# Attention block on eight cores: the sum of a section's first two probability tiles moved from GpSimd's adder to two DMAs

## Chip, cores and metric

The kernel runs on all 8 cores of one Trainium2 chip, each core on its own two images of the batch of 16. The time is the device time of the slowest core, in microseconds (us).

## What is computed

For each image x of 256 channels and 1024 positions: a group norm over 8 groups, three projections to q, k and v, attention with 8 heads of 32 channels over all 1024 positions, an output projection and the residual.

```python
xn = group_norm(x, gn_scale, gn_bias)                       # 16 x 256 x 1024
q, k, v = wq @ xn + bq, wk @ xn + bk, wv @ xn + bv          # 8 heads of 32 channels each
attn = softmax(q^T k / sqrt(32))                            # 1024 x 1024 per head, f32
out = x + wo @ (attn @ v) + bo
```

## The kernel before

Each image is one "body" of 32 steps. A step T handles one tile of 128 keys against 512 queries for 4 heads. Eight steps, all keys for one group of 4 heads and one half of the queries, are a section; there are four sections in a body and eight in the whole, called section 0 to section 7 here. m is a tile's number in its section, 0 to 7.

The engines follow orders that are written out by hand, and wait for each other by semaphores:

- TensorE (PE) writes a step's scores into `st` (L808), then multiplies the probabilities of two steps ago with v into `po` (L821), and then fills the jobs that the tables FIRST_JOBS and SECOND_JOBS put at this step: projections (`q`, `k`, `v`, L749 and L690), `norm` (L775) and `bound` (L780) for a bound on the scores, `sums` (the softmax denominators, L721) and `out` (output projection, L690). The jobs take the two PSUM banks `pj` in turn, so that a job can be filled only when the job two before it has been drained.
- ScalarE (ACT) turns `st` into `probs` by exp, one instruction for 2 heads (L430), two for a tile. `probs` is a ring of 5 tiles; before a slot is written again, the tile in it must have been used by PE and have been added up.
- VectorE (DVE) drains the jobs, in program order, and adds the probability tiles of a section up in `acc_v` (L630): tiles 2 to 6, one addition of 128x2048 per step, each a step after its exp. The first of them adds tile 2 to `acc_g`.
- GpSimd (POOL) makes `acc_g`, the sum of tiles 0 and 1, in two halves of 128x1024 (L353).
- `sums` multiplies `acc_v` and tile 7 with a column of ones, at the third step (m = 2) of the next section. It needs all five of DVE's additions.
- SyncE (SP) issues all DMAs: inputs, outputs, and the "stacking" copies of the rounded projections, `part_h` and `part_l`, into `qs` and `ks`.

What the change touches are these waits of the later users of the sum:

```python
if i == 0:
    dve.wait_ge(added_g, GPS_ADDED * (S + 1))      # DVE's first addition of a section
...
if m < GPS_TILES:
    act.wait_ge(added_g, GPS_ADDED * S + h + 1)    # exp into the ring slot of tile 0 or 1
```

Of the kernel before, what the change touches and what calls it, by code (L numbers as in the profile page):

```python
# [24 lines left out]
ALU = mybir.AluOpType  # L25
# [19 lines left out]
RING = 5  # L45
# [8 lines left out]

GPS_TILES = 2
VEC_TILES = tuple(range(GPS_TILES, MB - 1))
VEC_ADDED, GPS_ADDED = len(VEC_TILES), 2


PARTS_FIRST = [("q", 0), ("k", 0), ("k", 1), ("q", 1)]  # L60
# [76 lines left out]
def sums_number(S):  # L137

    return BODIES[(S + 1) // SECTIONS].number(("sums", (S + 1) % SECTIONS))
# [18 lines left out]
def attention_block(nc, x, wqT, wkT, wvT, woT, vectors, heads, out):  # L158
    with ExitStack() as ctx:
        def sb(name, shape, dt=F32):  # L160
            return ctx.enter_context(nc.sbuf_tensor(name, shape, dt))
# [4 lines left out]
        def sem(name):  # L166
            return ctx.enter_context(nc.semaphore(name))
# [11 lines left out]
        probs = sb("probs", [P, RING, HQ, HALF])  # L179
        acc_v, acc_g = sb("acc_v", [P, HQ, HALF]), sb("acc_g", [P, HQ, HALF])  # L180
# [42 lines left out]
        job_filled, job_drained = sem("job_filled"), sem("job_drained")  # L223
        parts_rounded, squared, squared_g = sem("parts_rounded"), sem("squared"), sem("squared_g")
        scores_ready, exp_done, pv_done = sem("scores_ready"), sem("exp_done"), sem("pv_done")
        added_v, added_g = sem("added_v"), sem("added_g")
        o_normalized, o_rounded, o_split = sem("o_normalized"), sem("o_rounded"), sem("o_split")
        inverse_link, gn_link, bound_link = sem("inverse_link"), sem("gn_link"), sem("bound_link")
        rstd_ready, gains_ready = sem("rstd_ready"), sem("gains_ready")
# [83 lines left out]
        @block.gpsimd  # L313
        def _(pool):
            def shift_row(g):

                for i, (rows, value) in enumerate(((ks, 1.0), (qs, 0.0))):
                    nc.gpsimd.memset(rows[K - 1:K, g, :, :].bitcast(F32), value).then_inc(rows_set, 1)
                    pool.wait_ge(rows_set, 2 * g + i + 1)

            def rstd(number):
                pool.wait_ge(job_drained, number)
                nc.gpsimd.tensor_tensor(gn[:, RSTD, :], gn[:, VAR, :], gn[:, POWER, :], ALU.pow).then_inc(rstd_ready, 1)

            nc.gpsimd.memset(gn[:, POWER, :], -0.5).then_inc(gps_constants, 1)
            nc.gpsimd.memset(ident[:, :], 0.0).then_inc(gps_constants, 1)
            pool.wait_ge(gps_constants, 2)
            nc.gpsimd.affine_select(out=ident[:, :], in_=ident[:, :], compare_op=ALU.not_equal, fill=1.0, base=0,
                                    pattern=[[-1, P]], channel_multiplier=1).then_inc(gps_constants, 1)
            pool.wait_ge(gps_constants, 3)  # L330
            shift_row(0)
            rstd(Before.number(("var",)))
            for i, n in ((1, "k"), (2, "v"), (3, "o")):
                pool.wait_ge(weights_rounded, i + 1)
                nc.gpsimd.tensor_tensor(wl[n][:, :, :], raw[n], wh[n][:, :, :].bitcast(F32),
                                        ALU.subtract).then_inc(weights_split_g, 1)
            for i, (kind, h) in enumerate(PARTS_FIRST[:2]):
                pool.wait_ge(parts_rounded, i + 1)
                high = (part_h if kind == "q" else first_k[0])[:, HALF * h:HALF * h + HALF].bitcast(F32)
                nc.gpsimd.tensor_tensor(squares[:, i, :], high, high, ALU.mult).then_inc(squared_g, 1)  # L340
            pool.wait_ge(squared_g, 2)
            shift_row(1)

            for bd in BODIES:
                for s in range(STEPS):
                    T, S, m = STEPS * bd.b + s, SECTIONS * bd.b + s // MB, s % MB
                    if m == GPS_TILES - 1:
                        for h in range(2):
                            hs = slice(2 * h, 2 * h + 2)
                            pool.wait_ge(exp_done, 2 * T + h + 1)  # L350
                            if S > 0 and h == 0:
                                pool.wait_ge(added_v, VEC_ADDED * (S - 1) + 1)
                            nc.gpsimd.tensor_tensor(acc_g[:, hs, :], probs[:, (T - 1) % RING, hs, :],  # L353
                                                    probs[:, T % RING, hs, :], ALU.add).then_inc(added_g, 1)
                    if s == RSTD_STEP and not bd.last:
                        rstd(bd.number(("var",)))

        @block.scalar
        def _(act):
# [27 lines left out]
            def round_x(b, i):  # L387

                h, t = CHUNKS[i]
                hs = slice(HALF * h, HALF * h + HALF)  # L390
                act.wait_ge(gains_ready, b + 1)
                nc.scalar.activation(xh[:, t, hs], xs[:, b, t, hs], ACT.Identity, bias=gn[:, OFFSET, t:t + 1],  # L392
                                     scale=gn[:, GAIN, t:t + 1]).then_inc(x_rounded, 1)
# [15 lines left out]
            for bd in BODIES:  # L409
                for s in range(STEPS):  # L410
                    T, g = STEPS * bd.b + s, s // (NH * MB)
                    if s % (NH * MB) == 0:
                        act.wait_ge(bound_known, CT * bd.b + g + 1)
                    for h in range(2):
                        act.wait_ge(scores_ready, 2 * T + h + 1)
                        if T >= RING:
                            if h == 0:
                                act.wait_ge(pv_done, T - RING + 1)
                            S, m = (T - RING) // MB, (T - RING) % MB
                            if m < GPS_TILES:  # L420
                                act.wait_ge(added_g, GPS_ADDED * S + h + 1)
                            elif m in VEC_TILES and h == 0:
                                act.wait_ge(added_v, VEC_ADDED * S + VEC_TILES.index(m) + 1)
                            elif h == 0:
                                act.wait_ge(job_filled, sums_number(S))
                        elif T == RING - 1 and h == 0:
                            act.wait_ge(weights_split, 1)
                            act.wait_ge(weights_split_g, 3)
                            act.wait_ge(job_filled, Before.number(("bias",)))
                        nc.scalar.activation(probs[:, T % RING, 2 * h:2 * h + 2, :], st[h][:, :, :], ACT.Exp,  # L430
                                             bias=neg_bound[:, g:g + 1], scale=SCALE).then_inc(exp_done, 1)
                        for p, job in bd.at(s - 1 + h):
                            if job[0] in ("q", "k"):
                                (round_part if h else square_part)(bd, job, p)
                    for i, step in enumerate(CHUNK_STEPS):
                        if s == step and not bd.last:
                            round_x(bd.b + 1, i)

        @block.vector
        def _(dve):  # L440
# [178 lines left out]
            def add(T):  # L619

                S, i = T // MB, VEC_TILES.index(T % MB)
                dve.wait_ge(exp_done, 2 * T + 2)
                if i == 0:
                    dve.wait_ge(added_g, GPS_ADDED * (S + 1))
                    if S > 0:
                        dve.wait_ge(job_filled, sums_number(S - 1))
                else:
                    dve.wait_ge(added_v, VEC_ADDED * S + i)
                before = acc_v if i else acc_g
                nc.vector.tensor_tensor(acc_v[:, :, :], before[:, :, :], probs[:, T % RING, :, :],  # L630
                                        ALU.add).then_inc(added_v, 1)
# [23 lines left out]
            for bd in BODIES:  # L655
                for s in range(STEPS):
                    T = STEPS * bd.b + s
# [254 lines left out]
```

## Time and profile before

| | us |
|---|---|
| median of 3 runs (266.87, 266.89, 278.77) | 266.89 |
| span of the profiled execution, slowest core (core 3) | 264.6 |
| spans of the eight cores | 262.9 to 264.6 |
| difference of the median and the profiled span | 2.3 |

No time of its own was kept for the profiled execution; its span is from the first to the last instruction of the slowest core. What lies around it is taken as the difference of 2.3 us to the median of the runs. A predicted time is a predicted span and these 2.3 us.

In the rows, a line such as L430 is a line of the kernel before; "out<-in" names the tiles that an instruction writes and reads; "x4" says that four instructions in a row are shown as one; what stands in brackets is the idle time of the engine before it and who ended it. The start of an instruction and its length added give its end.

### The profile page before, as it was taken

Reading aid. Unit: us, or ns where it says so; the run is one execution under the profiler, and the core shown is the slowest. Engines: PE = TensorE matmul, PEld = TensorE weight load, DVE = VectorE, ACT = ScalarE, POOL = GpSimd, SP = SyncE. Lnnn points to the kernel's source line nnn. Section 1 sums busy time; section 2 is a strip of 40 time slices with the busy share of each in tenths; the row PEclk is TensorE's granted clock in tenths of the full one; section 3 lists DMA queues with packets and bytes.
Section 4 is the critical chain, followed back from the end, with each engine's and each line's share of the span. In section 5 each row is a group of like instructions: output and inputs, shape, how many; then the busy total and the mean of one; then the engine's idle time right before and its main releaser. Section 6 shows DMA issues by size and latency. Waiting matters only on the chain.

```text
span 264.6 us, 3316 instructions; the slowest of 8 cores (262.9 to 264.6 us)
## 1 busy us (share of the span) xinstructions
PE 226.5 (86%) x1228; PEld 111.3 (42%) x1228; DVE 175.5 (66%) x218; ACT 162.0 (61%) x172; POOL 59.9 (23%) x34
## 2 busy tenths in 40 slices
PE   0459749997995899899999798999999999999993
PEld 0447635443441744344425443545244333334452
DVE  3495705677239993399449932996389639939962
ACT  2163216774688187677766576677766869867600
POOL 8454903301060001500160007000700060060000
PEclk9999976998899599999999999999999999999998
DMA  6905999158397001718870008087740200000022
GB/s 153 301 32 78 125 126 133 20 79 118 50 142 91 0 2 32 87 38 118 116 91 0 4 0 119 0 121 120 113 89 0 82 0 0 2 0 1 0 81 79
DMA packets 10260, 18.17 MB, mean 69 GB/s; under 512 B 1152, under 2 KB 2304, under 8 KB 10240
## 3 DMA queue, kind: packets, MB, share of 16 engines
q1 hardware_dynamic: 10240, 17.90, 42.2%
q8 instruction: 12, 0.20, 0.4%
q14 instruction: 8, 0.07, 0.1%
HBM read 3.22 MB, written 2.10 MB: 20 GB/s over the span
## 4 chain that ended last, share of the span: by engine, by line
PE 54%; DVE 17%; ACT 12%; issue 7%; DMA 7%; SPq 1%; POOL 0%; ACTq 0%; DVEq 0%; POOLq 0%
PE st L808 16%; PE po L821 13%; DVE acc_v L630 10%; ACT probs L430 9%; PE pj L749 7%; PE pj L690 7%; PE pj L721 5%; DMA ks<-ol 4%; DMA xs<-x 2%; PE st L749 2%; ACT squares L384 2%; PE st L829 1%; PE pj L775 1%; DVE scratch L552 1%; DVE scratch L557 1%
## 5 line engine op out<-in xcount | busy, mean ns | idle before, releaser
L430 ACT ACTIVATE probs<-st,neg_bound 128x1024 f32<-128x1024 f32 x128 | 135.9, 1113 | 56.6 <-PE st L808 56.4
L808 PE MATMUL st<-qs,ks 97*128 97x512 f32 x256 | 85.6, 441 | 12.6 <-ACT probs L430 7.5
L630 DVE TENSOR_TENSOR acc_v<-acc_v,probs 128x2048 f32<-128x2048 f32 x32 | 73.2, 2287 | 1.9 <-DVE acc_v L630 0.5
L353 POOL TENSOR_TENSOR acc_g<-probs 128x1024 f32<-128x1024 f32 x16 | 37.7, 2376 | 150.4 <-ACT probs L430 150.4
L808 PEld LDWEIGHTS st<-qs,ks 97*128 97x128 f32 x256 | 44.4, 197 | 61.7 <-ACT probs L430 40.1
L821 PE MATMUL po<-probs,v 128*32 128x512 f32 x512 | 68.8, 611 | 0.0
L587 DVE SCALAR_TENSOR_TENSOR part_l<-pj,vec,part_h 128x512 fp32r<-128x512 f32 x12 | 9.0, 750 | 22.5 <-ACT part_h L372 22.5
L552 DVE STREAM_TRANSPOSE scratch<-pj 128x512 f32<-128x512 f32 x7 | 5.0, 717 | 24.1 <-PE pj L721 24.1
L821 PEld LDWEIGHTS po<-probs,v 128*32 128x32 f32 x512 | 10.4, 108 | 23.8 <-issue 23.8
L630 DVE TENSOR_TENSOR acc_v<-acc_g,probs 128x2048 f32<-128x2048 f32 x8 | 18.3, 2284 | 0.0
L372 ACT ACTIVATE part_h<-pj,vec 128x512 fp32r<-128x512 f32 x12 | 8.3, 690 | 14.8 <-PE pj L749 14.8
L602 DVE TENSOR_REDUCE norms<-pj 128x1 f32<-128x512 f32 x14 | 9.5, 685 | 7.3 <-PE pj L775 7.2
L593 DVE COPY v<-pj 128x512 f32<-128x512 f32 x7 | 4.8, 689 | 12.0 <-PE pj L690 11.8
L784 PE MATMUL pj<-mv,group_mean 128*128 128x2 f32 x4 | 0.8, 279 | 9.6 <-DVE mv L460 9.6
L457 DVE BATCH_NORM_STATS2 bn<-xs 128x6 f32<-128x512 f32 x8 | 5.3, 682 | 4.6 <-DMA xs<-x 4.5
L384 ACT ACTIVATE squares<-part_h 128x512 bf16<-128x512 f32 x13 | 8.1, 623 | 0.1
L392 ACT ACTIVATE xh<-xs,gn 128x512 fp32r<-128x512 f32 x8 | 6.2, 810 | 2.1 <-DVE gn L485 2.1
L721 PE MATMUL pj<-acc_v,ones 128*32 128x512 f32 x56 | 7.4, 597 | 0.0
L721 PE MATMUL pj<-probs,ones 128*32 128x512 f32 x56 | 7.3, 592 | 0.0
L690 PE MATMUL pj<-wvh,xh 128*128 128x256 f32 x28 | 7.1, 341 | 0.2 <-issue 0.2
L829 PE MATMUL st<-group_mean 128*128 128x128 f32 x44 | 7.2, 334 | 0.0
L829 PEld LDWEIGHTS st<-group_mean 128*128 128x128 f32 x44 | 6.7, 243 | 0.8 <-issue 0.8
(127 smaller groups left out, 220.9 us busy)
## 6 DMA issues: line engine op xcount, KB each, us to landing
qs<-part_h SPq DMA_DIRECT2D x16, 256.0 KB, 5.8
ks<-part_h SPq DMA_DIRECT2D x12, 256.0 KB, 5.8
qs<-part_l SPq DMA_DIRECT2D x8, 256.0 KB, 7.0
ks<-part_l SPq DMA_DIRECT2D x6, 256.0 KB, 6.9
out<-xs SPq DMA_DIRECT2D x3, 512.0 KB, 4.1
xs<-x SPq DMA_DIRECT2D x4, 256.0 KB, 4.6
xs<-x SPq DMA_DIRECT2D x1, 1024.0 KB, 10.9
ks<-oh SPq DMA_DIRECT2D x4, 256.0 KB, 11.3
```

Source lines behind the costliest of these rows:

```text
L353: nc.gpsimd.tensor_tensor(acc_g[:, hs, :], probs[:, (T - 1) % RING, hs, :], probs[:, T % RING, hs, :], ALU.add).then_inc(added_g, 1)
L384: nc.scalar.activation(squares[:, n % 2, :], high[:, HALF * h:HALF * h + HALF].bitcast(F32), ACT.Square).then_inc(squared, 1)
L430: nc.scalar.activation(probs[:, T % RING, 2 * h:2 * h + 2, :], st[h][:, :, :], ACT.Exp, bias=neg_bound[:, g:g + 1], scale=SCALE).then_inc( ...
L587: nc.vector.scalar_tensor_tensor(out=low[:, hs], in0=bank[:, :], scalar=vec[:, BQ if kind == "q" else BK, g:g + 1], in1=high[:, hs].bitcas ...
L602: nc.vector.tensor_reduce(norms[:, int(kind == "k"), h:h + 1], bank[:, :], AX_X, ALU.max).then_inc(job_drained, 1)
L630: nc.vector.tensor_tensor(acc_v[:, :, :], before[:, :, :], probs[:, T % RING, :, :], ALU.add).then_inc(added_v, 1)
L690: ins = nc.tensor.matmul(bank, lhs(a, t), rhs(c, t), start=i == 0, stop=i == len(terms) - 1)
L721: ins = nc.tensor.matmul(bank[D * j:D * j + D, :], ones[:, :], tile[:, j, :], start=start, stop=stop)
L749: ins = nc.tensor.matmul(bank[:, :], w[a][:, t, P * g:P * g + P], (xh, xl)[c][:, t, HALF * h:HALF * h + HALF], start=i == 0 and t == 0, st ...
L808: ins = nc.tensor.matmul(st[e][:, j, :], ks[0:K, g, 2 * e + j, P * m:P * m + P], qs[0:K, g, 2 * e + j, HALF * h:HALF * h + HALF], start=Tr ...
L821: ins = nc.tensor.matmul(po[S % 2][D * j:D * j + D, :], v[:, T // STEPS % 2, m, P * g + D * j:P * g + D * j + D], probs[:, T % RING, j, :] ...
L829: nc.tensor.matmul(st[0][:, 0, 0:P], group_mean[:, :], group_mean[:, :], start=True, stop=True)
```

## The change

GpSimd no longer adds. When tile 0 of a section has been written, it issues a DMA that copies the tile into `acc_g`; when tile 1 has been written and this copy has landed, it issues a DMA that adds tile 1 to what stands in `acc_g`. Each DMA moves the whole tile, 128 partitions of 8 KB, 1 MB. DVE's first addition of a section waits for the second DMA, exp into the slot of tile 0 for the first, exp into the slot of tile 1 for the second.

```diff
-                    if m == GPS_TILES - 1:
-                        for h in range(2):
-                            hs = slice(2 * h, 2 * h + 2)
-                            pool.wait_ge(exp_done, 2 * T + h + 1)
-                            if S > 0 and h == 0:
-                                pool.wait_ge(added_v, VEC_ADDED * (S - 1) + 1)
-                            nc.gpsimd.tensor_tensor(acc_g[:, hs, :], probs[:, (T - 1) % RING, hs, :],
-                                                    probs[:, T % RING, hs, :], ALU.add).then_inc(added_g, 1)
+                    if m == 0:
+                        pool.wait_ge(exp_done, 2 * T + 2)
+                        if S > 0:
+                            pool.wait_ge(added_v, VEC_ADDED * (S - 1) + 1)
+                        pool.dma_start(acc_g[:, :, :], probs[:, T % RING, :, :]).then_inc(tile_copied, 16)
+                    elif m == GPS_TILES - 1:
+                        pool.wait_ge(exp_done, 2 * T + 2)
+                        pool.wait_ge(tile_copied, 16 * (S + 1))
+                        pool.dma_start(acc_g[:, :, :], probs[:, T % RING, :, :],
+                                       accum_op=ALU.add).then_inc(tile_added, 16)
...
-                            if m < GPS_TILES:
-                                act.wait_ge(added_g, GPS_ADDED * S + h + 1)
+                            if m == 0 and h == 0:
+                                act.wait_ge(tile_copied, 16 * (S + 1))
+                            elif m < GPS_TILES and h == 0:
+                                act.wait_ge(tile_added, 16 * (S + 1))
...
                 if i == 0:
-                    dve.wait_ge(added_g, GPS_ADDED * (S + 1))
+                    dve.wait_ge(tile_added, 16 * (S + 1))
```

GpSimd's program at the start of the first body, before (-) and after (+). `gn` is the small instruction of the second image's group norm, `ks` and `qs` are constant rows:

```order
 L318 MEMSET ks 1x4096
 L318 MEMSET qs 1x4096
-L353 TENSOR_TENSOR acc_g<-probs 128x1024 x2
+L351 DMA acc_g<-probs 128x2048
+L355 DMA acc_g<-probs 128x2048
 L323 TENSOR_TENSOR gn<-gn 128x2
-L353 TENSOR_TENSOR acc_g<-probs 128x1024 x14
+L351 DMA acc_g<-probs 128x2048
+L355 DMA acc_g<-probs 128x2048
```

The two additions of a section have become two DMAs; the pair repeats for all eight sections, and the group norm's instruction keeps its place behind section 0's pair. No other engine's instructions change their order, only what some of them wait for.

VectorE's program around the first addition of section 0 in the changed kernel, with the semaphores that each waits for (L634 is the line that was L630; L591 and L469 to L475 drain the jobs `q` and `mean`):

```order
60 L597 COPY v<-pj 128x512 [waits job_filled]
61 L634 TENSOR_TENSOR acc_v<-acc_g,probs 128x2048 [waits tile_added,exp_done]
62 L634 TENSOR_TENSOR acc_v<-acc_v,probs 128x2048 [waits added_v,exp_done]
63 L591 SCALAR_TENSOR_TENSOR part_l<-pj,vec,part_h 128x512 [waits parts_rounded,job_filled]
64 L469 COPY gn<-pj 128x2 [waits job_filled]
65 L471 TENSOR_TENSOR gn<-mv,gn 128x2 [waits gn_link]
```

Row 61 is where the DMA's landing is waited for, in the place where GpSimd's `added_g` stood; rows 62 to 65 are queued behind it.

## Rows read from the trace of the kernel before

**Rows 1.** The page: TensorE's total, and its granted clock in 40 slices

```profile
PE 226.5 (86%) x1228; PEld 111.3 (42%) x1228; DVE 175.5 (66%) x218; ACT 162.0 (61%) x172; POOL 59.9 (23%) x34
...
PEclk9999976998899599999999999999999999999998
```

**Rows 2.** DMA issues: line, engine, count, KB each, median us to landing

```profile
qs<-part_h SPq DMA_DIRECT2D x16, 256.0 KB, 5.8
...
out<-xs SPq DMA_DIRECT2D x3, 512.0 KB, 4.1
...
xs<-x SPq DMA_DIRECT2D x1, 1024.0 KB, 10.9
...
out<-xs SPq DMA_DIRECT2D x2, 256.0 KB, 2.9
```

**Rows 3.** Groups by line: busy us, mean ns, idle before

```profile
L630 DVE TENSOR_TENSOR acc_v<-acc_v,probs 128x2048 f32<-128x2048 f32 x32 | 73.2, 2287 | 1.9 <-DVE acc_v L630 0.5
L353 POOL TENSOR_TENSOR acc_g<-probs 128x1024 f32<-128x1024 f32 x16 | 37.7, 2376 | 150.4 <-ACT probs L430 150.4
```

**Rows 4.** ScalarE's timeline: exps ending with tile 0 of sections 0, 1, 2, 4, 6, 7

```profile
38.54 2.12 ACT L430 ACTIVATE probs<-st,neg_bound 128x1024 f32<-128x1024 f32 x2 [10.38 <-PE st L808]
...
67.35 2.12 ACT L430 ACTIVATE probs<-st,neg_bound 128x1024 f32<-128x1024 f32 x2 [0.83 <-PE st L808]
...
97.68 4.29 ACT L430 ACTIVATE probs<-st,neg_bound 128x1024 f32<-128x1024 f32 x4 [1.18 <-PE st L808]
...
151.51 4.29 ACT L430 ACTIVATE probs<-st,neg_bound 128x1024 f32<-128x1024 f32 x4 [1.42 <-PE st L808]
...
205.50 4.29 ACT L430 ACTIVATE probs<-st,neg_bound 128x1024 f32<-128x1024 f32 x4 [1.76 <-PE st L808]
...
225.63 4.25 ACT L430 ACTIVATE probs<-st,neg_bound 128x1024 f32<-128x1024 f32 x4 [0.36 <-PE st L808]
```

**Rows 5.** VectorE's timeline: first addition of sections 0, 1, 2, 4, 6, 7

```profile
48.91 2.28 DVE L630 TENSOR_TENSOR acc_v<-acc_g,probs 128x2048 f32<-128x2048 f32 x1
...
83.31 2.29 DVE L630 TENSOR_TENSOR acc_v<-acc_g,probs 128x2048 f32<-128x2048 f32 x1
...
113.64 2.28 DVE L630 TENSOR_TENSOR acc_v<-acc_g,probs 128x2048 f32<-128x2048 f32 x1
...
167.47 2.28 DVE L630 TENSOR_TENSOR acc_v<-acc_g,probs 128x2048 f32<-128x2048 f32 x1
...
219.37 2.28 DVE L630 TENSOR_TENSOR acc_v<-acc_g,probs 128x2048 f32<-128x2048 f32 x1
...
239.50 2.28 DVE L630 TENSOR_TENSOR acc_v<-acc_g,probs 128x2048 f32<-128x2048 f32 x1
```

**Rows 6.** VectorE's timeline: drains of the two `q` jobs of section 0

```profile
55.16 0.75 DVE L587 SCALAR_TENSOR_TENSOR part_l<-pj,vec,part_h 128x512 fp32r<-128x512 f32 x1 [1.56 <-ACT part_h L372]
...
61.89 0.75 DVE L587 SCALAR_TENSOR_TENSOR part_l<-pj,vec,part_h 128x512 fp32r<-128x512 f32 x1 [0.71 <-ACT part_h L372]
```

**Rows 7.** TensorE's timeline: jobs filled after a drain, sections 0, 1, 2, 4, and `sums` of section 6

```profile
62.79 0.35 PE L787 MATMUL pj<-gn,group_mean 128*128 128x2 f32 x2 [1.78 <-DVE part_l L587]
...
86.73 0.99 PE L780 MATMUL pj<-by_head,ones 128*128 128x4 f32 x4 [3.66 <-DVE by_head L512]
...
121.25 0.73 PE L749 MATMUL pj<-xh,wkh 128*128 128x512 f32 x2
...
170.88 0.39 PE L775 MATMUL pj<-squares,same_head 128*128 128x512 bf16 x1
...
233.95 1.04 PE L721 MATMUL pj<-acc_v,ones 128*32 128x512 f32 x8
```

**Rows 8.** VectorE's timeline: drains that free those banks in sections 2 and 4

```profile
118.23 0.74 DVE L587 SCALAR_TENSOR_TENSOR part_l<-pj,vec,part_h 128x512 fp32r<-128x512 f32 x1
...
169.67 0.74 DVE L574 SCALAR_TENSOR_TENSOR xs<-pj,vec,xs 128x512 f32<-128x512 f32 x1
```

**Rows 9.** VectorE's timeline: the last addition of all

```profile
250.38 2.28 DVE L630 TENSOR_TENSOR acc_v<-acc_v,probs 128x2048 f32<-128x2048 f32 x1
```

More of the change, by code:

```diff
@@ L56 @@
 VEC_TILES = tuple(range(GPS_TILES, MB - 1))
-VEC_ADDED, GPS_ADDED = len(VEC_TILES), 2
+VEC_ADDED = len(VEC_TILES)
 PARTS_FIRST = [("q", 0), ("k", 0), ("k", 1), ("q", 1)]
@@ L225, in attention_block @@
         scores_ready, exp_done, pv_done = sem("scores_ready"), sem("exp_done"), sem("pv_done")
-        added_v, added_g = sem("added_v"), sem("added_g")
+        added_v, tile_copied, tile_added = sem("added_v"), sem("tile_copied"), sem("tile_added")
         o_normalized, o_rounded, o_split = sem("o_normalized"), sem("o_rounded"), sem("o_split")
```

## The prediction

> **What bounds the kernel now.** I read the page's totals first, then the chain that ended last, and then, since the change only moves the moment at which one sum is ready, the timelines of ScalarE, VectorE and TensorE around the start of each section. TensorE is busy for 86% of the span and nearly always at its full clock; VectorE is busy for 66% and GpSimd for 23% [rows 1]. So over most of the span TensorE's order sets the pace, and GpSimd is no bound: its 16 additions take 37.7 us together, with 150 us of waiting for exp ahead of them [rows 3]. But VectorE is an in-order engine that both adds tiles and drains TensorE's two job banks. Whoever makes VectorE wait at the first addition of a section makes every drain behind it late. That is the one place to look at.
>
> **What is removed.** Two additions of 2.38 us on GpSimd per section [rows 3]. The first starts when the first half of tile 1 is there, 1.06 us before its end [rows 4], so the sum is ready 3.7 us after tile 1's end. VectorE never waits for it in the trace: before the first addition of a section it has no idle time that GpSimd ended [rows 5]. Taking these additions away gains nothing by itself. VectorE's additions took 2287 ns in the mean over 32, with or without GpSimd beside them, so I see no slowing by GpSimd that would go away either [rows 3].
>
> **What is added: a chain of two DMAs.** The copy starts when exp has ended tile 0, the accumulating DMA when the copy has landed and tile 1 is there. Tile 1 comes one step after tile 0, and 64 steps in a span of 264.6 us make 4.1 us a step, sooner than I expect a copy of 1 MB to land, so the sum is ready T = copy + accumulation after the end of tile 0. T is the unknown of this case, for the trace shows no DMA issued by GpSimd, none that adds and none from SBUF to SBUF over all 128 partitions.
>
> - Copy. The stores of 256 and 512 KB landed 2.9 and 4.1 us after issue, which makes 1.2 us for a further 256 KB and 1.7 us that don't depend on size; for 1 MB, 1.7 + 4 x 1.2 = 6.5 us [rows 2]. From above, the one load of 1 MB took 10.9 us, but behind other loads. From below I allow 5.4 us, a little less than the line through the two stores. I take 6.5.
> - Accumulation. From below, like a copy, 5.4 to 6.5. If it must read both the tile and the accumulator, and each read costs what a copy costs, 13. I take 9.5, halfway between 6.5 and 13, nearer to neither, since nothing here decides.
> - So T = 16, with 10.8 and 19.5 as the ends where nothing else is on the queues.
> - Contention. Stacking copies of 256 KB are in flight at the start of most middle sections, and take 5.8 us themselves against the 2.9 of a store of that size [rows 2]. For sections 1 to 5 I add 1 us to T, and up to 4 for the upper end.
>
> What the Trainium skill says here, in a sentence apart: its page "DMA: Bandwidth & Descriptors", section "Anatomy of one DMA — SWDGE (gpsimd) path", gives about 2.0 us and the bytes at 436 GB/s for a DMA issued by GpSimd, 4.4 us for 1 MB, and by that T would be 8.8 and next to nothing would be added; the stores of this trace cost 1.2 us per 256 KB, twice as much as that rate, so the trace speaks against it. The page "Collectives: The Full Stack" holds that a reducing DMA is slower because it makes two source reads; no run here shows that yet.
>
> **Where the time until now is covered.** From the end of tile 0 to VectorE's first addition there are, by sections: 0: 40.66 to 48.91, 8.25 us; 1: 69.47 to 83.31, 13.84; 2: 101.97 to 113.64, 11.67; 4: 155.80 to 167.47, 11.67; 6: 209.79 to 219.37, 9.58; 7: 229.88 to 239.50, 9.62 [rows 4, 5]. Sections 3 and 5 look like section 2 and are counted as it is. Up to T = 8.25 nothing at all moves. Beyond that:
>
> - Section 0, T = 16: VectorE starts 7.75 late. It had idled 1.56 and 0.71 us before the two `q` drains [rows 6], which absorbs 2.3; the second drain released TensorE at once (1.78 idle before L787) [rows 7]. Cost 5.45.
> - Section 1, T = 17: 3.16 late. TensorE stood still for 3.66 us for what VectorE does right behind this addition [rows 7], so all of it counts. Cost 3.2.
> - Section 2, T = 17: 5.33 late. The `q` drain ends at 118.97 and TensorE fills the same bank at 121.25, 2.28 of slack [rows 7, 8]. Cost 3.05, and the same for sections 3 and 5: 9.15.
> - Section 4, T = 17: 5.33 late. The `out` drain ends at 170.41, the norm job wants its bank at 170.88, 0.47 of slack [rows 7, 8]. Cost 4.9.
> - Section 6, T = 16: no jobs are in the way, but the ring is. Exp of section 7's tile 0, at 227.75 (two exps behind 225.63) [rows 4], writes over tile 3 of section 6, so it needs the first two of VectorE's additions: 209.79 + 16 + 4.7 = 230.5. Section 7's tile 0 is 2.7 late. (`sums`, at 233.95, waits for the five additions too, to 237.5; that gap closes again while section 7 waits for its own DMAs.)
> - Section 7, T = 16: the first addition can start at 229.88 + 2.7 + 16 = 248.6 instead of 239.50, 9.1 late, and from there VectorE's five additions and two `out` drains run as a chain of 13.2 us to the last addition's end at 252.66 [rows 5, 9], behind which only the tail stands. Sections 6 and 7 together cost 9.1.
>
> Sum: 5.45 + 3.2 + 9.15 + 4.9 + 9.1 = 31.8. What TensorE loses in one section isn't given back later, for its order is the bound (86% busy [rows 1]), so the costs add. Span 264.6 + 31.8 = 296.4, and with the 2.3 around it 298.7 us, 12% slower than the median of 266.89.
>
> Things with one answer: GpSimd's group norm instruction stays behind section 0's pair and is wanted only behind a product that was filled at 62.79 us [rows 7], by when both DMAs should have landed (40.7 + 16 = 57): nothing. The time that GpSimd needs to issue a DMA is inside T. Copies into `acc_g` wait for the first addition of the section before, long over: nothing. The exps into the slots of tiles 0 and 1 come later than VectorE's wait except in section 6, where it is inside the 2.7. The stacking copies get later by what the two DMAs take of the engines, but have a section's time until they are read: nothing, at worst inside the upper end.
>
> **Rivals.**
>
> A. The cover holds: T is 12.6 or less. By the same formulas T = 12.6 costs 2.05 in section 0, 0.5 in section 4 and 3.0 at the end, 5.5 us, which is 2%; T = 10.8 costs 0.25 and 1.2, and gives 268.3. Two DMAs each as quick as the fastest line through the stores would do it, if an accumulation costs the same as a copy and the stacking copies don't matter. For it: the engines are idle at the start of sections 6 and 7, where the cost is greatest, and GpSimd's DMAs go over all partitions. Against it: even with the 6.5 of a copy twice, T is 13, 6.7 us, 273.6. Gives 267 to 272. This is the case that isn't slower. The page's rule of 2.0 us and 436 GB/s (in the Trainium skill, as above) would come out here, at T = 8.8 and 266.9 us.
>
> B. The DMAs collide: both ends of the transfers are at their worst, an accumulation of 13 us and 4 more from the stacking copies in sections 1 to 5. T = 19.5 costs 8.95 + 5.7 + 3 x 5.55 + 7.4 + 16.1 = 54.8, and 4 x 5 for the collisions make 75: 341.7 us. Beyond that the exp ring stalls in all sections and each microsecond of T costs 8. For it: a stacking copy of 256 KB takes twice a store's time [rows 2], so these transfers do crowd each other. Against: sections 0, 6 and 7 have little or nothing on the queues.
>
> C. Faster by over 2%: it would need GpSimd's additions to be holding VectorE back, by 5 us in all; VectorE's additions all take one time [rows 3]. Nearly excluded.
>
> D. TensorE's clock. The granted clock fell in three stretches of this span, one of them next to the wait of 3.66 us [rows 1, 7]. New waits of 3 to 5 us in most sections may bring more such stretches. A term of some microseconds on top, not in the sum; it is in the range.
>
> **How the numbers follow.** Chances: the forecast, T from 12.6 to 18 in the middle and 274 to 320 us, 0.58; A 0.16; B, 320 and more, 0.24; C 0.02. The range from 268 (T = 10.8) to 341 (both worst) leaves out what is left of A below, and the far end of B. A measurement of this kernel can tell about 2% from no change. Faster 0.02, same 0.16, slower 0.82.
>
> **What would show it.** In the profile of the changed kernel: two DMA groups by GpSimd of 1 MB, 8 each, with a time to landing; the wait of VectorE's first addition (L634) for the accumulating DMA, in all eight sections, some 8 us in section 0, 3 to 5 in the middle and 7 to 9 in sections 6 and 7; late starts of TensorE's fills behind drains; the last addition ending at about 284. If VectorE's first addition never waits for the DMA, A holds. If the landing of the accumulation is far from 9.5 us, or the middle sections' landings are far longer than those of sections 6 and 7, that term is what was mis-sized. The prediction is wrong as a whole if T stays small, or if the time goes to something outside these waits.

## The result, and the profile after

| | before | after |
|---|---|---|
| median, us | 267.08 (4 runs) | 312.32 (4 runs, 312.23 to 312.51) |
| ratio to before, 95% interval | | 1.169 (1.166 to 1.171) |
| span of the profiled execution | 264.6 (core 3) | 310.2 (core 5) |

The changed kernel is 17% slower; 298.7 us had been forecast, in a range from 268 to 341. The spans of the slowest cores differ by 45.6 us. Now and then one execution of any of these kernels is a few per cent longer, with a lower granted clock on the cores of one die (278.77 us in one run of the kernel before); the ratios leave such executions out.

The page of the changed kernel first, its lines for [rows 1, 2], the group of VectorE's first additions and GpSimd's DMAs:

```profile
PE 238.7 (77%) x1228; PEld 118.0 (38%) x1228; DVE 176.1 (57%) x218; ACT 162.3 (52%) x172; POOL 34.0 (11%) x34
...
PEclk9999978955897569997999779978999689999999
...
L634 DVE TENSOR_TENSOR acc_v<-acc_g,probs 128x2048 f32<-128x2048 f32 x8 | 18.3, 2292 | 46.3 <-DMA acc_g<-probs 46.3
...
acc_g<-probs POOLq DMA_DIRECT2D x16, 1024.0 KB, 7.0
qs<-part_h SPq DMA_DIRECT2D x16, 256.0 KB, 6.1
...
out<-xs SPq DMA_DIRECT2D x3, 512.0 KB, 3.4
```

VectorE now stands 46.3 us before its eight first additions, each time for a DMA into `acc_g`; before, it never did [rows 5]. Its own busy time is what it was (176.1 against 175.5 us [rows 1]). TensorE is busy for 12.2 us more with the same 1228 products, and its granted clock is low in many more slices.

ScalarE's timeline of the changed kernel, the exps with tile 0 of sections 0, 1, 2, 4, 6 and 7, as [rows 4]. Tile 0 is the last pair of each row, but the first of the row at 251.42 (it ends at 253.54). In sections 3 and 5, not shown, it ends at 152.63 and 221.94:

```profile
38.31 2.12 ACT L434 ACTIVATE probs<-st,neg_bound 128x1024 f32<-128x1024 f32 x2 [9.47 <-PE st L812]
...
79.16 2.12 ACT L434 ACTIVATE probs<-st,neg_bound 128x1024 f32<-128x1024 f32 x2 [1.23 <-PE st L812]
...
117.85 4.29 ACT L434 ACTIVATE probs<-st,neg_bound 128x1024 f32<-128x1024 f32 x4 [1.41 <-PE st L812]
...
183.17 4.29 ACT L434 ACTIVATE probs<-st,neg_bound 128x1024 f32<-128x1024 f32 x4 [3.14 <-PE st L812]
...
251.42 4.20 ACT L434 ACTIVATE probs<-st,neg_bound 128x1024 f32<-128x1024 f32 x4 [0.60 <-issue]
...
269.07 4.35 ACT L434 ACTIVATE probs<-st,neg_bound 128x1024 f32<-128x1024 f32 x4 [0.35 <-PE st L812]
```

VectorE's timeline, the first addition of each of the eight sections, as [rows 5], in brackets now the wait for the DMA:

```profile
61.97 2.29 DVE L634 TENSOR_TENSOR acc_v<-acc_g,probs 128x2048 f32<-128x2048 f32 x1 [12.00 <-DMA acc_g<-probs]
...
102.75 2.29 DVE L634 TENSOR_TENSOR acc_v<-acc_g,probs 128x2048 f32<-128x2048 f32 x1 [7.72 <-DMA acc_g<-probs]
...
138.63 2.29 DVE L634 TENSOR_TENSOR acc_v<-acc_g,probs 128x2048 f32<-128x2048 f32 x1 [4.75 <-DMA acc_g<-probs]
...
170.08 2.29 DVE L634 TENSOR_TENSOR acc_v<-acc_g,probs 128x2048 f32<-128x2048 f32 x1 [5.03 <-DMA acc_g<-probs]
...
204.28 2.29 DVE L634 TENSOR_TENSOR acc_v<-acc_g,probs 128x2048 f32<-128x2048 f32 x1 [5.08 <-DMA acc_g<-probs]
...
240.08 2.29 DVE L634 TENSOR_TENSOR acc_v<-acc_g,probs 128x2048 f32<-128x2048 f32 x1 [6.19 <-DMA acc_g<-probs]
...
266.49 2.29 DVE L634 TENSOR_TENSOR acc_v<-acc_g,probs 128x2048 f32<-128x2048 f32 x1 [3.58 <-DMA acc_g<-probs]
...
286.13 2.29 DVE L634 TENSOR_TENSOR acc_v<-acc_g,probs 128x2048 f32<-128x2048 f32 x1 [1.97 <-DMA acc_g<-probs]
```

From these two views T, the time from the end of tile 0 to the sum (here: to VectorE's first addition, which starts 0.1 us after the landing), can be read for each section, and how much longer each section has become (from its tile 0 to the next one's, on the profiled cores; the last to the end of the span):

| section | T | VectorE's wait | longer by | forecast |
|---|---|---|---|---|
| 0 | 21.5 | 12.0 | 12.0 | 5.5 |
| 1 | 21.5 | 7.7 | 8.4 | 3.2 |
| 2 | 16.5 | 4.8 | 4.2 | 3.05 |
| 3 | 17.4 | 5.0 | 7.3 | 3.05 |
| 4 | 16.8 | 5.1 | 6.1 | 4.9 |
| 5 | 18.1 | 6.2 | 6.0 | 3.05 |
| 6 and 7 | 12.95, 12.7 | 3.6, 2.0 | 1.9 | 9.1 |

All of the 45.6 us are in these sections, and they lie where the waits are. The 1.9 us of the end are too few by chance: VectorE's last addition ends 25.9 us after section 7's tile 0, before 22.8, so the DMAs cost 3.1 us there, but the tail behind it took 10.9 us on the profiled core and 11.9 on that of the kernel before, where other cores have 10.9 too. The chain that ended last has the DMAs themselves (start, length). The first three are the copy and the accumulation of section 0 and the accumulation of section 1; then come both of section 5 and both of section 6:

```profile
41.03 10.96 DMA acc_g<-probs
52.56 9.31 DMA acc_g<-probs
...
88.43 14.24 DMA acc_g<-probs
...
222.24 5.41 DMA acc_g<-probs
228.18 11.82 DMA acc_g<-probs
...
253.84 4.84 DMA acc_g<-probs
259.44 6.97 DMA acc_g<-probs
```

The copy of section 0 fell into a stretch with the queues busy for 0.93 of the time, here by the windows view (length, busy time and count of PE, PEld, DVE, ACT and POOL, clock, DMA share, GB/s):

```profile
41.00:52.00 11.00, 9.90 (x46) 5.19 (x45) 4.15 (x8) 6.39 (x7) 0.76 (x1) 0.82 0.93 174
```

The kernel before shows what was there already, in the page's DMA row (a digit for each 6.6 us):

```profile
DMA  6905999158397001718870008087740200000022
```

Its queues are full, at 125 to 135 GB/s, until 47 us, and nearly empty behind that. In the changed kernel they run at 132 to 141 GB/s until 47 us and at 202 to 235 from there until the copy lands at 52.0: it landed 5 us after the older transfers were through, about what a copy takes alone.

In sections 6 and 7, with no stacking copies about, the copies of 1 MB landed after 4.8 us and the accumulations after 7.0. In the others the two took up to 11.0 and 14.2. SP's queue shows what they met in section 1, six stacking copies issued from 83.08 to 88.94:

```profile
83.08 2.02 SPq L252 DMA_DIRECT2D ks<-part_h  x2
85.14 1.85 SPq L255 DMA_DIRECT2D ks<-part_l  x1
87.13 1.18 SPq L252 DMA_DIRECT2D ks<-part_h  x2
88.35 0.59 SPq L255 DMA_DIRECT2D ks<-part_l  x1
```

And TensorE's timeline, its waits for what is queued behind the late addition on VectorE, as [rows 7]; the last rows are of sections 3, 4 and 5:

```profile
67.38 1.22 PE L753 MATMUL pj<-xh,wqh 128*128 128x512 f32 x2 [7.01 <-DVE part_l L591]
...
73.39 0.56 PE L791 MATMUL pj<-gn,group_mean 128*128 128x2 f32 x2 [3.09 <-DVE part_l L591]
...
106.18 0.98 PE L784 MATMUL pj<-by_head,ones 128*128 128x4 f32 x4 [11.47 <-DVE by_head L516]
...
144.04 1.22 PE L753 MATMUL pj<-xh,wkh 128*128 128x512 f32 x2 [2.54 <-DVE part_l L591]
...
176.68 2.05 PE L812 MATMUL st<-qs,ks 97*128 97x512 f32 x4 [6.78 <-issue]
...
207.29 0.61 PE L779 MATMUL pj<-squares,same_head 128*128 128x512 bf16 x1 [4.60 <-DVE xs L578]
...
244.89 1.22 PE L694 MATMUL pj<-oh,woh 128*128 128x512 f32 x2 [3.72 <-DVE largest L524]
```

Sections 0, 1, 2, 4 and 5 lose by the mechanism of the prediction: a bank isn't drained, since the drain stands behind the addition. Section 3's wait, 6.78 us, is called "issue" by the profile. It is TensorE's wait for the decision on the bound, which it reads at this step before it goes on; VectorE works that decision out behind its first two additions, with `neg_bound` (L532) ending at 175.46, and TensorE goes on at 176.68. Products that took 0.73 us for two before take 1.22 behind such waits: the lower clock. In the 2 to 4 us behind each of the seven waits shown, the granted clock was 0.50, the lower of its two levels (1.2 GHz of 2.4).

### The profile page after: what moved, and what is told of

Read it like the earlier page. It is cut to its first block, busy times and chain, and to the rows that moved or that the text cites. A ratio compares the mean times of both kernels' runs of the same rounds, so it can differ in the third digit from the quotient of the medians.

```text
span 310.2 us, 3308 instructions; the slowest of 8 cores (302.2 to 310.2 us)
## 1 busy us (share of the span) xinstructions
PE 238.7 (77%) x1228; PEld 118.0 (38%) x1228; DVE 176.1 (57%) x218; ACT 162.3 (52%) x172; POOL 34.0 (11%) x34
## 4 chain that ended last, share of the span: by engine, by line
DMA 41%; PE 24%; DVE 19%; issue 7%; ACT 6%; SPq 1%; POOL 0%; DVEq 0%; POOLq 0%; ACTq 0%
DMA acc_g<-probs 36%; DVE acc_v L634 14%; PE st L812 7%; PE po L825 6%; ACT probs L434 5%; DMA ks<-ol 4%; PE pj L753 4%; PE pj L694 3%; DMA xs<-x 2%; PE st L753 2%; PE st L833 1%; DVE xs L578 1%; DVE part_l L591 1%; PE pj L779 1%; PE po L725 1%
## 5 line engine op out<-in xcount | busy, mean ns | idle before, releaser
L812 PE MATMUL st<-qs,ks 97*128 97x512 f32 x256 | 88.1, 454 | 16.9 <-issue 6.8
L634 DVE TENSOR_TENSOR acc_v<-acc_v,probs 128x2048 f32<-128x2048 f32 x32 | 73.2, 2287 | 2.2 <-DVE acc_v L634 0.5
L825 PE MATMUL po<-probs,v 128*32 128x512 f32 x512 | 72.3, 640 | 0.0
L812 PEld LDWEIGHTS st<-qs,ks 97*128 97x128 f32 x256 | 46.7, 205 | 66.7 <-ACT probs L434 35.2
L634 DVE TENSOR_TENSOR acc_v<-acc_g,probs 128x2048 f32<-128x2048 f32 x8 | 18.3, 2292 | 46.3 <-DMA acc_g<-probs 46.3
L351 POOL DMA_DIRECT2D acc_g<-probs x8 | 4.7, 589 | 162.6 <-ACT probs L434 101.6
L591 DVE SCALAR_TENSOR_TENSOR part_l<-pj,vec,part_h 128x512 fp32r<-128x512 f32 x12 | 9.0, 748 | 21.9 <-ACT part_h L374 21.9
L597 DVE COPY v<-pj 128x512 f32<-128x512 f32 x7 | 4.8, 689 | 14.3 <-PE pj L694 14.1
L355 POOL DMA_DIRECT2D acc_g<-probs x8 | 7.0, 871 | 51.1 <-DMA acc_g<-probs 32.3
L784 PE MATMUL pj<-by_head,ones 128*128 128x4 f32 x12 | 2.2, 289 | 11.5 <-DVE by_head L516 11.5
L779 PE MATMUL pj<-squares,same_head 128*128 128x512 bf16 x14 | 6.1, 437 | 5.7 <-DVE xs L578 4.6
L753 PE MATMUL pj<-xh,wqh 128*128 128x512 f32 x12 | 4.9, 491 | 7.0 <-DVE part_l L591 7.0
L694 PE MATMUL pj<-wvh,xh 128*128 128x256 f32 x28 | 7.8, 368 | 0.2 <-issue 0.2
```

The lines of the kernel that those rows point to most:

```text
L591: nc.vector.scalar_tensor_tensor(out=low[:, hs], in0=bank[:, :], scalar=vec[:, BQ if kind == "q" else BK, g:g + 1], in1=high[:, hs].bitcas ...
L694: ins = nc.tensor.matmul(bank, lhs(a, t), rhs(c, t), start=i == 0, stop=i == len(terms) - 1)
L753: ins = nc.tensor.matmul(bank[:, :], w[a][:, t, P * g:P * g + P], (xh, xl)[c][:, t, HALF * h:HALF * h + HALF], start=i == 0 and t == 0, st ...
L779: ins = nc.tensor.matmul(bank[:, :], same_head[:, :], squares[:, (n - 1) % 2, :], start=True, stop=True)
L812: ins = nc.tensor.matmul(st[e][:, j, :], ks[0:K, g, 2 * e + j, P * m:P * m + P], qs[0:K, g, 2 * e + j, HALF * h:HALF * h + HALF], start=Tr ...
L825: ins = nc.tensor.matmul(po[S % 2][D * j:D * j + D, :], v[:, T // STEPS % 2, m, P * g + D * j:P * g + D * j + D], probs[:, T % RING, j, :] ...
```

## The experiments

All ratios are to the kernel before, run beside them, with their 95% intervals.

**The copy by DMA, the addition by GpSimd's adder.**

```diff
-                        pool.dma_start(acc_g[:, :, :], probs[:, T % RING, :, :],
-                                       accum_op=ALU.add).then_inc(tile_added, 16)
+                        for h in range(2):
+                            hs = slice(2 * h, 2 * h + 2)
+                            nc.gpsimd.tensor_tensor(acc_g[:, hs, :], acc_g[:, hs, :],
+                                                    probs[:, T % RING, hs, :], ALU.add).then_inc(tile_added, 1)
```

> The copy stays a DMA, tile 1 is added to it by GpSimd's adder instead of by the second DMA. Theory W (the time is VectorE's wait for the sum at the start of a section, cost = landing minus cover): in the changed kernel the copies took 4.8 to 11.0 us, GpSimd's adder needs 4.8 for the tile, so the sum is ready some 9 to 11.6 us after tile 0 in sections 1 to 7 and about 16 in section 0; only section 0 pays, 5 to 8 us, and 0 to 2 at the end: 272 to 277 us. Rival R (the DMA traffic itself is the cost, as it crowds the stacking copies that TensorE needs): half the traffic is left, about half the loss, 285 to 292 us.

275.67 us, ratio 1.032 (1.029 to 1.035). VectorE waits in section 0 alone. Its row:

```profile
56.46 2.29 DVE L636 TENSOR_TENSOR acc_v<-acc_g,probs 128x2048 f32<-128x2048 f32 x1 [7.63 <-POOL acc_g L357]
```

8 us lost, with half the DMA traffic still there. On the profiled core section 0 is 6.5 us longer and section 7 1.4 us; the others are as they were, within 0.4 us. So the waits are what costs: a copy by DMA and an addition by GpSimd are covered in seven of eight sections.

The 1.4 us of the end are not a wait for the sum. GpSimd's additions now run later and fall beside VectorE's conversion of the attention output, `oh` (L573), which took 0.43 us alone, here 1.21, 1.07, 1.73 and 2.11 in sections 2, 4, 6 and 7. In all four it ended 0.3 us after GpSimd's addition, which in section 2 ended at 119.86:

```profile
118.94 1.21 DVE L573 CAST oh<-scratch 128x512 fp32r<-128x512 f32 x1
```

In sections 6 and 7 this alone puts VectorE's first addition off by 1.3 and 1.7 us.

**Two copies.** The second DMA without its `accum_op`, so tile 0 is missing from the denominators.

```diff
-                        pool.dma_start(acc_g[:, :, :], probs[:, T % RING, :, :],
-                                       accum_op=ALU.add).then_inc(tile_added, 16)
+                        pool.dma_start(acc_g[:, :, :], probs[:, T % RING, :, :]).then_inc(tile_added, 16)
```

> The second DMA is a plain copy of tile 1 over tile 0, same bytes, no adding (the denominators leave tile 0 out). Theory W with an accumulation that is dearer than a copy: undisturbed the accumulation landed after 7.0 us and a copy after 4.8, so each section's sum is there 2 to 3 us sooner, and the loss falls by 2.3 x 6 or 7 sections, 14 to 18 us: 294 to 299 us. Rival: adding is free, what takes long are the bytes and what else is on the queues: 308 to 312 us.

293.98 us, ratio 1.101 (1.097 to 1.105): 18 us less than with the accumulation. The second DMA's landing fell from 7.0, 9.4 and 14.2 us (shortest, median, longest) to 4.7, 7.6 and 12.4, read here on core 3. Adding this 1 MB costs 2.3 us over copying it (7.0 against 4.7, each alone on the queues). VectorE's waits fell with it, from 46.3 to 30.5 us.

**The sum added last.** VectorE starts with tiles 2 + 3 and adds `acc_g` in its fifth addition; the DMAs are unchanged.

```diff
-                before = acc_v if i else acc_g
-                nc.vector.tensor_tensor(acc_v[:, :, :], before[:, :, :], probs[:, T % RING, :, :],
+                before = acc_v[:, :, :] if i > 1 else probs[:, (T - 1) % RING, :, :]
+                nc.vector.tensor_tensor(acc_v[:, :, :], before, probs[:, T % RING, :, :],
                                         ALU.add).then_inc(added_v, 1)
+                if i == VEC_ADDED - 1:
+                    dve.wait_ge(added_v, VEC_ADDED * S + i)
+                    dve.wait_ge(tile_added, 16 * (S + 1))
+                    nc.vector.tensor_tensor(acc_v[:, :, :], acc_v[:, :, :], acc_g[:, :, :],
+                                            ALU.add).then_inc(added_v, 1)
```

The waits that free a ring slot and `acc_g` move accordingly.

> Both DMAs stay as they are, but VectorE starts a section with tiles 2 + 3 and adds the DMAs' sum last, in its fifth addition; so nothing waits for the sum until some 20 us or more after tile 0. Theory W: the loss goes almost wholly, 267 to 273 us. Rival R (traffic): all the traffic is still there, so 295 to 312 us. Rival C (TensorE's lower clock was the cause and not a consequence): the clock stays low and the time with it, above 290 us.

268.87 us, ratio 1.007 (1.004 to 1.009). Of 45 us lost, 43.5 are back, with every DMA still issued. (The new order alone gains some 3.5 us, as the run without the DMAs shows below, so the waits stand for some 40 of them.) The page of this kernel:

```profile
PE 227.2 (85%) x1228; PEld 109.5 (41%) x1228; DVE 176.3 (66%) x218; ACT 162.0 (61%) x172; POOL 34.0 (13%) x34
...
PEclk9999989998899999997799999999999999999999
```

TensorE's busy time and clock are back at those of [rows 1], so the low clock had followed the waits and did not cause them. The landings are as long as ever (6.9, 9.1 and 14.3 us for the accumulation); VectorE never waits for one. What is left is the ring: exp waits 8.0 us in five places for the slots of tiles 0 and 1, most of all here, in section 0:

```profile
61.57 2.12 ACT L434 ACTIVATE probs<-st,neg_bound 128x1024 f32<-128x1024 f32 x2 [3.63 <-DMA acc_g<-probs]
```

**DMAs only in the last two sections, and only in the first two.** The two ways of making `acc_g` stand side by side, chosen by section.

```diff
-                    if m == 0:
+                    if S in DMA_SECTIONS and m == 0:
...
-                    elif m == GPS_TILES - 1:
+                    elif S in DMA_SECTIONS and m == GPS_TILES - 1:
...
+                    elif m == GPS_TILES - 1:    # GpSimd's two additions, as before
```

> DMAs only in sections 6 and 7, where no stacking copies are in flight; GpSimd's adder in sections 0 to 5. Theory W: the sum is there 12.8 us after tile 0 as in the changed kernel, 3.2 us more than the cover of 9.6, of which the end pays 2 to 3.5: 269 to 271 us. Rival (each pair of DMAs costs alike, an eighth of 45 us each): 278 us.

> DMAs only in sections 0 and 1, GpSimd's adder in sections 2 to 7. In the changed kernel sections 0 and 1 are 12.0 and 8.4 us longer than before; if sections are independent, 267 + 20 = 285 to 289 us. If part of these 20 us came from elsewhere (what one section starts late the next may make up), less: 275 to 282. With an equal price for each pair it would be 278.

Sections 6 and 7: 271.47 us, ratio 1.017 (1.010 to 1.023). Sections 0 and 1: 286.10 us, ratio 1.066 (1.052 to 1.081). The same DMAs cost some 4 us in one place and some 18 us in the other; the table of sections has 1.9 and 20.4. Of the 4 us, VectorE's last addition accounts for 3.0 (it ends 25.8 us after section 7's tile 0 instead of 22.8). On the slowest core section 3 was 1.5 us longer too, ahead of any of these DMAs, with 1.5 us more in TensorE's products; one core of the kernel before shows the same.

With the DMAs in sections 0 and 1, the waits there are those of the changed kernel, 12.03 and 7.76 us, and so is the loss, 12.06 and 8.38 us on the profiled core. Sections 2, 4, 5 and 6 are as long as before, within 0.01 us; section 3 is again 1.5 us longer and the tail 1.0 us shorter. So the losses of the sections add up and are not made up later.

**Smaller stacking copies in sections 2 to 5.** The copies move an eighth of their columns; the rest of `qs` and `ks` isn't written anew.

```diff
-                hs = slice(HALF * h, HALF * h + HALF)
+                hs = slice(HALF * h, HALF * h + (HALF if G < 2 else HALF // 8))
                 sp.wait_ge(parts_rounded, part_number(G, kind, h))
```

> The changed kernel with the stacking copies of sections 2 to 5 cut to an eighth of their columns (64 of 512; the rest of qs and ks keeps the data of the image or group before, so this leaves out stacking). Contention theory: what made the landings in sections 2 to 5 longer (9.3 to 11.8 us for the accumulation against 7.0 in sections 6 and 7) are the stacking copies; without them 7 us there, VectorE's wait in these four sections 21 us less 4 x 2.5 to 3, and the time falls by 8 to 14: 298 to 304 us. Rival: the landings are long there for another reason (GpSimd's issue, what VectorE does), 309 to 312 us.

293.56 us, ratio 1.096 (1.086 to 1.107): 18.8 us less than the changed kernel, more than expected. Two of VectorE's first additions, of sections 3 and 5 (in the changed kernel 5.03 and 6.19 us of waiting):

```profile
163.14 2.29 DVE L634 TENSOR_TENSOR acc_v<-acc_g,probs 128x2048 f32<-128x2048 f32 x1 [2.01 <-DMA acc_g<-probs]
...
223.19 2.29 DVE L634 TENSOR_TENSOR acc_v<-acc_g,probs 128x2048 f32<-128x2048 f32 x1 [1.60 <-DMA acc_g<-probs]
```

In section 2 VectorE is idle for 1.2 us instead of 4.75 and in section 4 for 1.0 instead of 5.1; over all sections its first additions wait 32.0 us instead of 46.3. In sections 2 to 5 the copies landed after 4.8 to 5.1 us and the accumulations after 7.0 to 8.4, where the changed kernel has 5.4 to 6.3 and 9.3 to 11.8. So the stacking copies are what lengthens the landings there. Sections 2 and 5, 1.3 and 1.7 us late, were no longer than before, and section 4, 1.1 us late, by 0.7: as the slacks of 2.28 and 0.47 us in the prediction have it. This run leaves open how much of its gain is due to `qs` and `ks` themselves landing sooner.

**Each DMA in two halves.**

```diff
+                        for h in range(2):
+                            hs = slice(2 * h, 2 * h + 2)
+                            pool.wait_ge(exp_done, 2 * T + h + 1)
...
-                        pool.dma_start(acc_g[:, :, :], probs[:, T % RING, :, :]).then_inc(tile_copied, 16)
+                                pool.dma_start(acc_g[:, hs, :], probs[:, T % RING, hs, :]).then_inc(copied[h], 16)
```

> Each of the two DMAs is split into two of 512 KB, one for each half of the tile, each with a semaphore of its own; the half of a copy starts 1.1 us sooner and the accumulation of one half runs beside the copy or accumulation of the other. If the fixed part of a landing counts (1.7 us of 4.8 and of 7.0), the sum is ready 2 to 3 us sooner in each section: 292 to 300 us. If the transfers are bound by bytes and by what is in flight, and GpSimd's issue of 0.6 to 0.9 us for each DMA adds, 308 to 316 us.

301.38 us, ratio 1.125 (1.114 to 1.136), 11 us less. VectorE waits 38.8 us instead of 46.3. The gain is in the sections with free queues (0.93 and 1.55 us of waiting in sections 6 and 7) and in sections 1, 2 and 4 (4.85, 2.95 and 2.90); section 0 gained nothing (14.10 us), nor did sections 3 and 5 (5.38 and 6.09). 301.4 is just above the 292 to 300 that were expected: starting sooner helps, but not in every section. That the bytes of others are in the way in the three that gained nothing is a reading; this run doesn't show it.

**The new order without the DMAs.** The kernel before, with GpSimd's additions, and VectorE's edit of "the sum added last" (it waits for `added_g`).

```diff
-                before = acc_v if i else acc_g
+                before = acc_v[:, :, :] if i > 1 else probs[:, (T - 1) % RING, :, :]
...
+                if i == VEC_ADDED - 1:
+                    dve.wait_ge(added_g, GPS_ADDED * (S + 1))
```

> The control for the order of VectorE's additions: the kernel before, GpSimd adding, but VectorE starting with tiles 2 + 3 and adding GpSimd's sum last. If the new order by itself is neutral, 266 to 268 us, and what the DMAs cost when they are covered is the difference of 268.9 to this. If the new order itself gains (the last additions no longer wait one on the other), 263 to 266, and if it costs, 268 to 270.

263.88 us, ratio 0.986 (0.976 to 0.995), and again with more rounds:

> The kernel before with the sum added last once more, beside the one with the sum second and with more rounds, since its interval (0.976 to 0.995) was wide: 263 to 265 us, a ratio of 0.985 to 0.990.

263.50 us, ratio 0.987 (0.982 to 0.991): 1.3% faster, a small gain, but with all of the interval below 1. This is the fastest kernel of the study, ahead of both. It also says what the DMAs cost when VectorE never waits for them: 268.87 against 263.88, 5 us. By the medians over the cores, sections 0, 2 and 6 are 2.1, 2.5 and 0.8 us longer with the DMAs, the sections whose exps wait most for them. The last additions, with that of `acc_g` at the very end, where [rows 9] have 250.38 for the last:

```profile
246.12 2.28 DVE L631 TENSOR_TENSOR acc_v<-acc_v,probs 128x2048 f32<-128x2048 f32 x1
248.44 2.29 DVE L636 TENSOR_TENSOR acc_v<-acc_v,acc_g 128x2048 f32<-128x2048 f32 x1
```

**The sum second.** The last kernel, but `acc_g` is added right behind tiles 2 + 3.

```diff
-                if i == VEC_ADDED - 1:
+                if i == 1:
```

> The kernel before, GpSimd adding, VectorE starting a section with tiles 2 + 3 and adding GpSimd's sum second, so that behind the exp of tile 6 there is one addition and not two. If the end of the span hangs on VectorE's additions behind the last exps, some 2 us less than with the sum last (263.9): 261 to 263 us. If what the new order gains is only that the section's first addition is not in the way of the jobs behind it, the same as with the sum last, 263 to 265, or more, since two additions now stand at the place of the `q` drains: up to 267.

263.87 us, ratio 0.988 (0.983 to 0.993), the same as with the sum last. Two things cancel. The end is shorter, as the first expectation had it, but by 1.1 us: the last addition ends 22.35 us after section 7's tile 0, with the sum last 23.47, in the kernel before 22.79. And section 3, which the sum last makes 1.3 us shorter than before (26.2 us, before 27.5), is not shorter here (27.4). What both orders share is section 1: it took 32.6 us before and 29.0 to 30.2 in the three runs of the new orders (medians over the cores). There VectorE has one addition less ahead of `by_head`, and TensorE, which stood still 3.66 us for it [rows 7], waits 1.5 us.

## Why the prediction came out as it did

The sign, the mechanism and the place were right: two DMAs in a row land later than the cover lasts, VectorE's first addition of a section waits, and what it drains behind that makes TensorE late. Moving that one wait gave 43.5 of 45 us back, some 3.5 of them by the order itself. The sum of the forecast's costs was 31.8 us and the measured one 45.6. Step by step:

- **The price of an undisturbed DMA was too high.** Forecast 6.5 and 9.5 us, 16 together; in sections 6 and 7 it was 4.8 and 7.0, and T 12.95 and 12.7. The line through two stores to HBM [rows 2] did not carry over to SBUF. The end cost 1.9 us by the spans, 3.1 by VectorE's last addition, instead of 9.1, and the ring did not stall there. The page "DMA: Bandwidth & Descriptors" of the Trainium skill ("Anatomy of one DMA — SWDGE (gpsimd) path"), which the prediction set aside, comes to 4.4 us for the copy and is near the measured 4.8. With a second source read, as the page "Collectives: The Full Stack" of the Trainium skill ("The bandwidth ceiling: the fold count and why AG ≠ RS ≠ AR") has it for the adding step of a collective, an estimate with the first page's figures is 2.0 + 2 x 2.4 = 6.8 us, against 7.0 measured.
- **The price of company was far too low.** The forecast added 1 us in sections 1 to 5 and nothing in section 0. Measured T was 16.5 to 18.1 in sections 2 to 5, 3.7 to 5.3 us above an undisturbed pair, and 21.5 in sections 0 and 1, 8.7 above. So in sections 2 to 5 the 17 us of the forecast were met by luck, an undisturbed pair 3 us too dear and a company 3 to 4 us too cheap; sections 0 and 1 were missed by 5.5 and 4.5. That section 0 would be free was wrong on the page of the kernel before: its queues are full until 47 us. That it was stacking copies which filled them, I take from SP's order: 12 of 256 KB are issued from 22.3 to 30 us, 3.1 MB, which at 128 GB/s last until about 47. The run with small stacking copies shows the cause for sections 2 to 5; for 0 and 1 it is read from the trace.
- **T isn't just copy plus accumulation.** The forecast put the hand-overs at nothing; they cost 0.9 to 1.3 us a section. The copy is issued 0.3 us after tile 0's end (0.6 in section 0), the second DMA 0.5 to 0.8 us after the copy's landing, and VectorE starts 0.1 us after the second one's. That tile 1 would be there before the copy lands was right in all eight sections, though the bracket in GpSimd's row of section 1, the second here, names exp:

```profile
84.53 1.11 ACT L434 ACTIVATE probs<-st,neg_bound 128x1024 f32<-128x1024 f32 x1
...
88.43 0.87 POOL L355 DMA_DIRECT2D acc_g<-probs  x1 [6.24 <-ACT probs L434]
```

  The first row is the last exp of tile 1, over at 85.64, while the copy issued at 81.58 landed at 87.88. The bracket names the last event on exp's semaphore, not the one that was needed.
- **Section 3 was charged by the wrong mechanism.** It has no slack of 2.28 us: TensorE itself waits at this step for VectorE's decision. It cost 7.3 us for a forecast of 3.05. In three kernels this section is longer by VectorE's wait and 2.3 us more: 5.0 and 7.3 here, 3.3 and 5.6 with two copies (core 3), 2.0 and 4.4 with small stacking copies. In all three TensorE's products took 2.2 to 2.3 us more in it than the 25.05 us that they took in it before, so that part is the lower clock behind the wait.
- **The slacks that were read from rows held.** With the T that was measured in each section, the same formulas give 11.0, 7.6, 2.5, 3.5, 4.7, 4.2 and 3.1 us, 36.6 together. What was not read but taken over from section 2 was off: section 3's slack, as above, and the cover of sections 3 and 5, 12.34 and 11.86 us for 11.67.
- **The rest, 9 us, is mostly beside TensorE's lower clock.** 3.8 of it are section 3's, 2.3 of them the clock's as above. The prediction named the clock (D) and left it out of the sum. TensorE's products took 12.2 us more in the changed kernel, 238.7 against 226.5, with the clock low behind the long waits; with the waits gone, 227.2. No run changed the clock by itself, so how much of the 9 us is its own in the other sections stays open.

That 298.7 was near 312.3 owes something to two errors of opposite sign, 7 us too much at the end and 21 too little before it.

Of the rivals, A (the cover holds, T up to 12.6) is near the truth in sections 6 and 7 alone. B (the DMAs collide) is right about sections 0 and 1, with T of 21.5 for its 19.5 and 23.5, and too dear for sections 2 to 5, with 16.5 to 18.1 for 23.5. C (faster) was rightly put aside for the order as it stands.

## What to carry to other kernels

When work moves from a slow engine to DMAs, compare the landing, not the engine's busy time, with the time until the first in-order consumer wants it, and take the landing from a stretch with the same company on the queues. If the consumer can take its operands in any order, let it take the late one last: that was worth 43 us here, of which the 3.5 us are part that the same order gains in the kernel that had no such wait. Read the queues' share in the stretch where the new DMA will start before calling that stretch free. A wait on an in-order engine that also drains another engine's banks passes to that engine, less only what slack it has at the next bank, and may pay again in a lower clock behind the wait.

## What the runs showed of the hardware

- A copy of 1 MB within SBUF over 128 partitions, issued by GpSimd, landed 4.8 us after issue; an accumulation of 1 MB of f32 into SBUF, 7.0 us. Against a copy in the same place (4.7 us) adding cost 2.3 us.
- With stacking copies of 256 KB in flight, which write 32 partitions each, the same DMAs took up to 11.0 and 14.2 us. At the start the queues moved 125 to 135 GB/s with those alone, 132 to 141 GB/s with the copy of 1 MB beside them, and 202 to 235 GB/s once it had them to itself.
- GpSimd's issue of a DMA shows as 0.56 us for a copy and 0.87 us for an accumulation. From one DMA's landing to the issue of the next that waited for it 0.5 to 0.8 us passed.
- A conversion from f32 to fp32r of 128x512 on VectorE took 0.43 us, and up to 2.11 us where GpSimd's addition ran beside it, each time until 0.3 us after that addition's end.
- The granted clock fell to 0.50 behind most of the new waits, and products that took 0.73 us for a pair then took 1.22.
